# Two conditional linear layers: the order of the W1 and W0 loads at the start, and of layer 1 of pair 0

## What was changed

On SyncE's queue all four loads of W1 are issued ahead of W0 of pair 0. On TensorE all W1 transposes come ahead of layer 0 of pair 0, and the transposes of that pair's sum (`transpose_x1(0)`) come right ahead of layer 0 of pair 1. On VectorE the sum of pair 0, its spread bias and its copy move behind the W1 copies and the two picks. No work is added or taken away.

```diff
@@ sync
             load_x(0)
-            for i in range(4 // W1_LOAD):
+            for i in range(S // W1_LOAD):
                 load_w1(i)
             sp.wait_ge(ids_loaded, 16)
             cats = categories(0)
             load_w0(0, cats)
-            for i in range(4 // W1_LOAD, S // W1_LOAD):
-                load_w1(i)
             load_x(1)
             load_w0(1, cats)
@@ vector
             copy_w1T(3)
-            dve.wait_ge(sums_turned, 1)
-            add_x(0)
-            spread_sum(0)
             copy_w1T(5)
-            dve.wait_ge(b0_ready, 1)
-            copy_x1T(0)
             copy_w1T(7)
             dve.wait_ge(w1_by_act, 4)
             dve.wait_ge(w1_by_dve, 4)
             for pair in range(DVE_PICKS):
                 pick_second_w1(pair, first_subs)
+            dve.wait_ge(sums_turned, 1)
+            add_x(0)
+            spread_sum(0)
+            dve.wait_ge(b0_ready, 1)
+            copy_x1T(0)
             add_x(1)
@@ tensor
             for s in range(2, 4):
                 transpose_w1(s)
+            for s in range(4, S):
+                transpose_w1(s)
             multiply_w0(0)
-            for s in range(4, 6):
-                transpose_w1(s)
+            transpose_x(1)
             pe.wait_ge(b0_ready, 1)
             transpose_x1(0)
-            for s in range(6, S):
-                transpose_w1(s)
-            transpose_x(1)
             multiply_w0(1)
             multiply_w1(0)
```

## The computation

```python
def layer0(x, cat, weight, bias):          # weight (64, 256, 256): 64 categories
    W = weight[cat]
    b = bias[cat]
    return jnp.einsum('bli,bio->blo', x, W) + b[:, None, :]

def layer1(x, sub, weight, bias):          # weight (8, 256, 256): 8 subjects
    W = weight[sub]
    b = bias[sub]
    return jnp.einsum('bnh,boh->bno', x, W) + b[:, None, :]

x = x + layer0(x, itok_B_2_61, ...)        # x is (32, 64, 256), float32
x = x + layer1(x, itok_B_0_7, ...)
```

## The kernel as it stood

| | before |
|---|---|
| median of 3 runs | 53.32 us (52.97 to 53.34) |
| the profiled execution: its own time, its span | 52.57 us, 50.8 us |
| TensorE matmul busy | 46.1 us (91%) |
| TensorE weight load busy | 32.8 us (65%) |
| VectorE busy | 29.2 us (58%) |
| ScalarE busy | 24.6 us (48%) |
| chain that ended last | PE 68%, DMA 14%, SPq (SyncE's queue, issuing) 9%, issue 2% |
| read from HBM | 12.67 MB, 375 to 394 GB/s in most slices of the loading |

### Profiler output for the unedited kernel

How to read it: one execution, slowest core, us unless ns; L and a number is a source line. 1 busy time by engine, 2 the same in 40 slices (tenths; PEclk the granted TensorE clock), 3 DMA queues, 4 the chain that set the end, 5 groups by cost and what they waited for, 6 DMA issues and landing times.

```text
span 50.8 us, 1188 instructions
## 1 busy us (share of the span) xinstructions
PE 46.1 (91%) x379; PEld 32.8 (65%) x379; DVE 29.2 (58%) x71; ACT 24.6 (48%) x44; POOL 12.6 (25%) x24
## 2 busy tenths in 40 slices
PE   1999998899599999999999999999999999999900
PEld 1667876489375866667666598666666586576400
DVE  1100255567856786696456846369696899636330
ACT  0650534044497399607869149950805300994000
POOL 3300000031005041555050550008288280000000
PEclk9999999999999999999999999999999999999999
DMA  0499999999999999999999999999994000056263
GB/s 0 69 288 400 389 390 381 392 372 388 375 375 386 387 374 360 382 379 373 373 374 370 382 386 389 394 376 386 376 377 170 35 13 0 4 202 206 101 209 103
DMA packets 10168, 14.84 MB, mean 292 GB/s; under 512 B 866, under 2 KB 5042, under 8 KB 10162
## 3 DMA queue, kind: packets, MB, share of 16 engines
q1 hardware_dynamic: 10064, 14.68, 81.4%
q10 hardware_dynamic: 98, 0.08, 0.8%
HBM read 12.67 MB, written 2.10 MB: 291 GB/s over the span
## 4 chain that ended last, share of the span: by engine, by line
PE 68%; DMA 14%; SPq 9%; issue 2%; DVE 1%
PE ps_prod L476 28%; PE ps_prod L444 26%; DMA w_all<-in_w 14%; PE ps_xT L420 4%; SPq L144 4%; PE ps_x1T L462 3%; PE ps_turn L462 3%; SPq L155 3%; PE ps_turn L420 2%; SPq L138 2%; SPq L147 1%; PE ps_xT L462 1%; DVE out_all L331 1%
## 5 line engine op out<-in xcount | busy, mean ns | idle before, releaser
L247 ACT ACTIVATE w_ring<-w_T 128x512 f32 x30 | 16.7, 620 | 8.4 <-PE ps_prod L476 7.6
L217 POOL TENSOR_TENSOR out_all<-out_all,x_ring 128x256 f32<-128x256 f32 x16 | 11.7, 731 | 28.4 <-DVE out_all L335 27.6
L444 PE MATMUL ps_prod<-w_all,xT_ring 128*64 128x256 f32 x128 | 15.7, 381 | 0.8 <-DMA w_all<-in_w 0.8
L476 PE MATMUL ps_prod<-w_ring,x1T_ring 128*64 128x256 f32 x128 | 15.6, 382 | 0.0
L444 PEld LDWEIGHTS ps_prod<-w_all,xT_ring 128*64 128x64 f32 x128 | 9.2, 137 | 5.4 <-issue 1.3
L476 PEld LDWEIGHTS ps_prod<-w_ring,x1T_ring 128*64 128x64 f32 x128 | 9.2, 136 | 4.4 <-issue 1.0
L315 DVE TENSOR_TENSOR x_ring<-ps_prod,x_all 128x256 f32<-128x256 f32 x16 | 6.8, 425 | 5.4 <-PE ps_prod L444 4.9
L331 DVE TENSOR_TENSOR out_all<-ps_prod,out_all 128x256 f32<-128x256 f32 x16 | 6.8, 423 | 5.0 <-PE ps_prod L476 4.5
L335 DVE STREAM_TRANSPOSE out_all<-sum_cols 128x256 f32<-128x256 f32 x16 | 7.0, 435 | 0.0
L227 ACT ACTIVATE xT_ring<-ps_xT 128x512 f32<-128x512 f32 x6 | 3.6, 594 | 5.0 <-PE ps_xT L420 5.0
L484 PE MATMUL ps_turn<-warm 128*128 128x256 bf16 x17 | 3.9, 406 | 1.1 <-DVE warm L340 1.1
(11 more groups left out here) (37 smaller groups left out, 24.9 us busy)
## 6 DMA issues: line engine op xcount, KB each, us to landing
w_all<-in_w SPq DMA_DIRECT2D x32, 256.0 KB, 7.9
x_all<-in_x SPq DMA_DIRECT2D x8, 256.0 KB, 9.1
w_nat<-in_w SPq DMA_DIRECT2D x4, 512.0 KB, 5.8
out<-out_all SPq DMA_DIRECT2D x7, 256.0 KB, 4.8
out<-out_all SPq DMA_DIRECT2D x2, 128.0 KB, 1.7
tables<-in_tables ACTq DMA_DIRECT2D x1, 80.0 KB, 2.9
id_rows<-in_ids ACTq DMA_DIRECT2D x1, 0.2 KB
```

Source lines behind the costliest of these rows:

```text
L217: nc.gpsimd.tensor_tensor(out_all[:, pair, :], out_all[:, pair, :], x1_ring[:, pair % 8, :], ALU.add).then_inc(rest_ready, 1)
L247: last = nc.scalar.activation(w1_ring[:, b % 8].rearrange("p k o -> p (k o)"), w1_T[:, bass.ds(subs[b % 8], 1)].rearrange("p a k o -> p (a ...
L444: last = nc.tensor.matmul(ps_prod0[pair % 2][half, 0:D], xT_ring[:, j % 4, k, u, half], w0_all[:, 2 * pair + h, k, :], start=(k == 0), sto ...
L476: last = nc.tensor.matmul(ps_prod1[pair % 2][half, 0:D], x1T_ring[:, pair % 8, k, half], w1_ring[:, (2 * pair + h) % 8, k, :], start=(k == ...
```

## Forecast, written ahead of the run

The load of W0 of pair 1 (13.57 us) was taken to set layer 0 of pair 1 at 13.70; pair 0's chain, ending about 13.83, would delay it and everything behind by 0.1 to 0.2 us: 53.5 us, between 53.0 and 54.1.

## On the chip

New time over old: 1.0157, so slower.

| | before | after |
|---|---|---|
| median, first measurement (4 runs each) | 53.33 us (52.97 to 53.40) | 53.91 us (53.49 to 54.06) |
| ratio, 95% interval | | 1.0157 (1.0097 to 1.0217) |
| median, second measurement (25 and 10 runs) | 52.92 us | 53.25 us, ratio 1.0055 (1.0014 to 1.0096) |
| median, third measurement (23 and 12 runs) | 52.94 us | 53.42 us, ratio 1.0060 (1.0011 to 1.0109) |
| the profiled execution: its own time, its span | 52.57 us, 50.8 us | 53.49 us, 51.7 us |

The kernel became slower in all three measurements, by 0.58, 0.33 and 0.48 us in the medians.

A forecast was written before the change was run, and what follows sets the result against it.

The forecast's parts named there:

- the start of layer 0 of pair 1 sets the end: TensorE: layer 0 of pair 1 begins at 13.70 us, then no idle stretch until the last product; its start counts.
- W0 of pair 1 would still land near 13.57 us: Load stream: W0 of pair 0 and W1's second half swap places, one megabyte before and after, so the landing stays.
- the late halves of W1 would come at 8.9 and 10.15 and W0 of pair 0 at 11.5: Loads to TensorE: exchanged places keep the old times 8.89, 10.15 and about 11.5 us.
- the chain of pair 0 would end 0.1 to 0.2 us behind what the load of pair 1 allows: VectorE, TensorE: picks end 12.95, sum 13.37, x1 transposes about 13.83 us, past 13.70; all behind shifts 0.1 to 0.2 us.
- forwarding the transposes of W1 gains nothing: TensorE: no W1 transpose lies on the path, before or after, so bringing them forward gains nothing.
- The risk priced at 53.9 us: Load stream: W0 of pair 0 lands half a microsecond late, pushing its chain behind 13.57; slower by over 1% had 0.20.
- The other rival, a better stream and 52.7 us: W1 loads back to back: W0 of pair 1 lands 0.6 us earlier, pair 0's sum follows; faster by over 1% had 0.07.
- a change within 1%: Whole kernel: time within 1% of the kernel before, chance 0.73.

## Afterwards

### Why the prediction missed, and what made the kernel slower

The main cause of the slowdown is that the first product of layer 0 of pair 1 starts later, and everything behind it only shifts: in nine traces of six kernels 37.0 to 37.3 us lay between that product and the end, whether it started at 13.70 or at 16.30. Two things make it late in the changed kernel. The larger is the load of its weights, W0 of pair 1, which lands in 32 parts (two loads of 16), all of which the product waits for: with all of W1 ahead of W0 of pair 0, the last part landed at 14.27 us in the mean of six traces, against 13.81 in three with the old order, while half of the parts were there at 12.87 and 12.89. The smaller is the chain of pair 0 (its layer 0, its sum behind the picks, the transposes of the sum): the product starts 0.27 to 0.29 us behind its last part with that chain in front, and 0.13 to 0.15 without, and 0.1 us of that is still there at layer 0 of pair 2. Together that is about 0.6 us, and the medians differ by 0.58, 0.33 and 0.48.

Point by point:

- That the start of layer 0 of pair 1 sets the end, and that the work behind it shifts as a whole, was right.
- That W0 of pair 1 would still land near 13.57 us, because the bytes ahead of it stay the same, is the step that failed: it put the price of the order of the loads at nothing, and the runs show about 0.46 us. (The bytes do stay the same, though what changes places is half a megabyte of W0 and one megabyte of W1.) It landed at 14.17, 14.33 and 14.51 in the three traces of the changed kernel. The argument counted bytes, and half of the parts did land as it says; but the wait ends with the last part. In addition 13.57 was a lucky draw: a second trace of the kernel before had 14.15, and the execution from which 13.57 was read took 52.57 us, where the median of its runs is 53.33. With the new order of loads and pair 0 so rewired that nothing of it stood in front of pair 1 the median was 53.58 us against 52.92.
- That the late halves of W1 would come at 8.9 and 10.15 and W0 of pair 0 at 11.5 failed with it: TensorE took them at 9.41, 10.76 and 12.22. Here too the trace that was read was an early one: these three transfers were complete at 9.36, 10.72 and 12.09, and those in the same places at 9.31, 10.67 and 12.05 in the second trace of the kernel before.
- That the chain of pair 0 would end 0.1 to 0.2 us behind what the load of pair 1 allows was right in size: 0.1 to 0.15 us by the traces. It held although every term of it was half a microsecond late, since the load of pair 0 stands in the same stream, complete 2.06 to 2.10 us ahead of that of pair 1 in all six traces with the new order (12.09 and 14.17 in the first), and both slip together. With the wait for that chain taken away, the product started 0.14 us behind its load. The times of that kernel and of the changed one beside it, 53.39 and 53.42 us, are too close to show the chain's part.
- That forwarding the transposes of W1 gains nothing fits the traces: the chain of the changed kernel runs through none of them.
- The risk priced at 53.9 us, with W0 of pair 0 half a microsecond late and W0 of pair 1 in its place, met the first median of 53.91 by luck. W0 of pair 0 was late, but W0 of pair 1 slipped with it, so the chain stood out by 0.1 to 0.15 us and not by half a microsecond. The other rival, a better stream and 52.7 us, did not come: in six traces with the new order no last part of W0 of pair 1 landed before 13.87.
- The change foretold was 0.1 to 0.2 us, and the measured one 0.33 to 0.58. The predicted 53.5 us fell 0.4 short of the 53.91 of the first measurement, and near the 53.25 and 53.42 of the two later ones; a change within 1% had been called the likeliest, and the first ratio's interval, 1.0097 to 1.0217, lies above that but for its lower edge.

How firmly each part stands: that the start of that product sets the time, and the chain's 0.1 to 0.15 us, are shown by every trace that bears on them. That the order of the loads carries a price of its own rests on the spread of times: with the new order and without the chain 11 of 22 runs took over 53.4 us, against 2 of 48 of the kernel before, and the medians are 53.40 and 52.94. The traces agree: the ranges of the landing overlap (13.87 to 14.78, against 13.57 to 14.15), but the last part lay 1.03 to 1.85 us behind half of the parts in the six with the new order, and 0.89 to 0.96 in the three with the old one. A ratio that keeps only the five fastest of 12 runs does not show the price where the wait for the chain was taken away (0.9984, 0.9926 to 1.0042), and does barely where the order of the loads alone was changed (1.0053, 1.0001 to 1.0105). Why the last part falls further behind in the new order stays open. It begins early: the second load of W1, with the same loads ahead of it in both orders, was complete at 7.71 to 8.62 us with the new order and at 7.40 to 7.98 with the old one. A weak stretch of the stream alone is not it: the kernel before can have one too (318 GB/s from 5 to 7.5 us, against 313 in the changed kernel), and the latest landing of the changed kernel, at 14.51, came with 374 GB/s there. Nor, by the times, is it that the loads are queued earlier: with the third and fourth load of W1 issued about 0.75 us later the kernel still took 53.38 us against 52.99.

### What to carry to other kernels

Where one transfer sets the path, ask when its last part lands, not when the bytes ahead of it have been moved; read that time from more than one trace, and compare the profiled execution with the median of its runs before a sum is built on it. Work that is moved to just in front of the product that such a transfer releases costs what it juts out beyond the landing, and both may slip together without that difference changing. When every trace shows the same time from one event to the end, the whole question is what sets that event.

### What the runs showed of the hardware

The same load of the same kernel landed 0.58 us apart in two executions (13.57 and 14.15), at a granted clock of 1.00 in both, and the span followed it (50.8 and 51.4 us). The last part of W0 of pair 1 came up to 1.85 us behind half of the parts (12.93 and 14.78, in the kernel where the order of the loads alone was changed).

In the kernel with the new orders of the engines and the old order of the loads TensorE had been idle for 1.43 us in front of the third load of W1, waiting for it, and its granted clock then fell to 0.50, the 1.2 GHz level. Its timeline and windows:

```profile
10.30 1.70 PE L431 MATMUL ps_prod<-identity,w_nat 128*128 128x128 f32 x8 [1.43 <-DMA w_nat<-in_w]
```

```profile
11.00:13.00 2.00, 2.00 (x11) 1.92 (x10) 0.69 (x1) 0.74 (x2) 0.00 (x0) 0.50 1.07 386
13.00:15.00 2.00, 2.00 (x13) 1.05 (x12) 1.04 (x3) 0.89 (x2) 0.00 (x0) 0.74 1.06 373
```

The eight transposes of W1 took 1.70 us there, and 1.10 in the changed kernel at the full clock. The other four runs of that kernel had a granted clock of 1.0 and took 54.16 to 54.54 us, this one 55.18.
